# Weight pieces of an embedding and MLP kernel in the layout of their slots, loaded in two DMAs instead of four

## Chip, cores and metric

The kernel runs on one core of one Trainium2 chip. The metric is the device time of one execution in microseconds (us), the median of several runs. Engines are called TensorE (PE in the profile), VectorE (DVE), ScalarE (ACT), GpSimd (POOL) and SyncE (SP).

## The reference

2048 samples have 26 fields with 8 indices each into a table of 125000 rows of 64 floats. The 8 rows of a field are summed, which makes 1664 features per sample; three residual blocks and a head follow, all in fp32:

```python
pooled = emb_table[x].sum(axis=2)
feat = pooled.reshape(x.shape[0], -1)
for w1, b1, w2, b2 in (...):          # hidden widths 1024, 1024, 512
    h = jax.nn.relu(feat @ w1 + b1)
    feat = jax.nn.relu(h @ w2 + b2 + feat)
return jax.nn.sigmoid(feat @ lin_w + lin_b)
```

## The kernel before

The batch is worked off in nine passes: seven wide ones of 256 samples (two units of 128) and two narrow ones of 128. Samples lie on the partitions when rows are fetched and pooled, and on the free axis when they are multiplied, so each chunk of two fields (128 features, 13 chunks) is turned by TensorE in between.

**Rows of the table.** GpSimd fetches most of them: `gather` issues for each field and unit 8 indirect DMAs (line 233), each of 128 rows of 256 bytes, into one of 12 slots of `rows`. Before a field it waits until the field twelve earlier is pooled (`fields_pooled`). Of the last chunk GpSimd fetches half; the other half is lent to SP (field 0 of the chunk) and ScalarE (field 1), which read the row numbers into registers (line 193, 16 at a time) and issue one DMA of 256 bytes for each row: 512 per unit, in 32 batches of 16 (line 567 for SP, 482 for ScalarE), into `shared`. VectorE sums the 8 rows of a field with one reduction (line 293), the fields strictly in order; many of the next pass are pooled between the evacuations of this pass.

**Weights.** The six matrices do not stay in SBUF. They are cut into 12 pieces (`PIECES`, two for each matrix), which go round four slots of `weights` once in every pass, 34.5 MB. SP loads a piece in `PARTS` = 4 DMAs (`load_part`, line 545), each of some of the piece's 128-row blocks, out of the matrix in DRAM as it stands. `stage` is SP's whole order of work: it waits until the pass before is pooled, then takes the row batches one after the other (64 in a wide pass, 32 in a narrow one) and behind each batch issues as many weight parts as are due, spread evenly over the first 0.75 of the batches (over all of them in the first narrow stage). In the last stage all 48 parts thus go into 24 batches. The first part of a piece waits in `piece_used` until TensorE has used the piece that the slot held. Behind the last stage SP loads the eight pieces that the last pass still needs. SP also loads the indices (line 537).

**TensorE** runs one pass after the other: `first_matrix` (line 402) chunk by chunk as features become ready, then `later_matrix` (line 432) through the other five matrices, then the head (line 445). `piece_landed` makes it wait for a piece: it counts 16 for each of the `PARTS` parts on the slot's semaphore.

**ScalarE** issues its rows of a pass (`fetch`), then ends the pass before (`finish`: the sigmoid, the store of the result at line 490, and a wait for the store to land). Behind the store of the last but one pass it goes over to `help_last`: in the last pass it copies the turned chunks (line 498) and evacuates sums in VectorE's place.

Of the kernel before, what the change touches and what calls it, by code (L numbers as in the profile page):

```python
# [4 lines left out]

def build_rec(nc, r_x, table, w1s, b1s, w2s, b2s, lin_w, lin_b, out):
    F32 = mybir.dt.float32
    U8 = mybir.dt.uint8
    ALU = mybir.AluOpType  # L10
# [5 lines left out]
    P = 128  # L16
# [2 lines left out]
    FEATS = FIELDS * DIM  # L19
    CHUNKS = FEATS // P  # L20
    FPC = P // DIM
    BLOCKS = len(w1s)
    HC = [w.shape[1] // P for w in w1s]
    HMAX = max(HC)
    WIDE = 2
    NARROW_PASSES = 2
# [2 lines left out]
    WSLOTS = 4  # L29
# [34 lines left out]

    BAND_ALL = [band_start(PASSES, 1, f) for f in range(FPC)]

    matrices = [w for pair in zip(w1s, w2s) for w in pair]
    ROWS = [w.shape[0] // P for w in matrices]
    COLS = [w.shape[1] // P for w in matrices]  # L70
    PIECES = []
    for i, (rs, cs) in enumerate(zip(ROWS, COLS)):
        r_cut, c_cut = (rs + 1) // 2, (cs + 1) // 2
        PIECES += ([(i, 0, r_cut, 0, cs), (i, r_cut, rs, 0, cs)] if i == 0 else
                   [(i, 0, rs, 0, c_cut), (i, 0, rs, c_cut, cs)])
    PIECE_COUNT = len(PIECES)

    PARTS = 4
    assert PIECE_COUNT % WSLOTS == 0
    WSIZE = max((r1 - r0) * (c1 - c0) * P for _, r0, r1, c0, c1 in PIECES)  # L80

    HID = sum(HC)
    RES = BLOCKS * CHUNKS
    HID0 = [sum(HC[:i]) for i in range(BLOCKS)]

# [4 lines left out]

    OUT0 = [sum(COLS[1:i]) for i in range(2 * BLOCKS)]

# [18 lines left out]

    LATER = sum(r * c for r, c in list(zip(ROWS, COLS))[1:])

# [4 lines left out]
    with ctx:  # L118
# [9 lines left out]
        weights = sb("weights", [P, WSLOTS, WSIZE])  # L128
# [17 lines left out]
        PER_BANK = BANK // (WIDE * P)  # L146
        first_sum = pb("first_sum", [P, HC[0], WIDE * P])
        turned = pb("turned", [P, 2, BANK])
# [34 lines left out]
        def block_of(j, k, m):  # L183
            _, r0, _, c0, c1 = PIECES[j]
            at = ((k - r0) * (c1 - c0) + m - c0) * P
            return weights[:, j % WSLOTS, at:at + P]
# [80 lines left out]
        def _(dve):  # L267
# [30 lines left out]
            def one_pass(p, units, early, after, after_units):  # L298
# [10 lines left out]
                blocks = done = 0  # L309
                for i in range(2 * BLOCKS):  # L310
                    blk, down = i // 2, i % 2
                    for m in range(COLS[i]):
                        if down:
                            n = blk * CHUNKS + m
                            total = sums[:, (OUT0[i] + m) % 2, 0:N]
                            col = VEC0[BLOCKS + blk] + m
                            dve.wait_ge(feat_summed, p * RES + (n + 1))
# [13 lines left out]
                        if i:  # L331
                            blocks += ROWS[i]
                        if after is not None:
# [36 lines left out]
        def _(pe):  # L370
# [7 lines left out]
            def piece_landed(p, j):  # L378
                pe.wait_ge(weight_landed[j % WSLOTS],
                           p * (PIECE_COUNT // WSLOTS * PARTS * 16) + (j // WSLOTS + 1) * PARTS * 16)  # L380

# [7 lines left out]
            def first_matrix(p, units):  # L389
                N = units * P  # L390
                turn(p, units, 0)
                for k in range(CHUNKS):
# [4 lines left out]
                    pe.wait_ge(feat_copied, p * CHUNKS + (k + 1))  # L397
                    j = 0 if k < PIECES[1][1] else 1
                    if k == PIECES[j][1]:
                        piece_landed(p, j)  # L400
                    for m in range(HC[0]):
                        last = nc.tensor.matmul(  # L402
# [8 lines left out]
            def later_matrix(p, units, i):  # L411
# [8 lines left out]
                for j in (2 * i, 2 * i + 1):  # L420
                    piece_landed(p, j)
                    for m in range(PIECES[j][3], PIECES[j][4]):
# [3 lines left out]
                        elif i > 1 and m == 0:  # L426
                            pe.wait_ge(ready, before + (ROWS[i] - 1))
                        bank = (OUT0[i] + m) % 2
                        for k in range(ROWS[i]):
                            if m == 0:  # L430
                                pe.wait_ge(ready, before + (k + 1))
                            last = nc.tensor.matmul(sums[:, bank, 0:N], block_of(j, k, m),  # L432
                                                    inputs[:, k, 0:N], start=(k == 0),
                                                    stop=(k == ROWS[i] - 1))
                        last.then_inc(done, 1)
                        if i == 2 * BLOCKS - 1 and m >= HEAD_LAG:
                            head(p, units, m - HEAD_LAG)
# [25 lines left out]
        def _(act):  # L463
# [30 lines left out]
            def help_last(p):  # L494
# [4 lines left out]
                for i in range(2 * BLOCKS):  # L499
                    blk, down = i // 2, i % 2  # L500
                    for m in range(COLS[i]):
                        total = sums[:, (OUT0[i] + m) % 2, 0:P] if i else first_sum[:, m, 0:P]
# [28 lines left out]
        def _(sp):  # L531
# [6 lines left out]
                             src.rearrange("(u s) c -> s u c", s=P)).then_inc(done, 16)  # L538

            def load_part(j, part):  # L540
                i, r0, r1, c0, c1 = PIECES[j]
                a, z = (r0 + (r1 - r0) * n // PARTS for n in (part, part + 1))
                width = (c1 - c0) * P
                to = weights[:, j % WSLOTS, (a - r0) * width:(z - r0) * width]
                sp.dma_start(to.rearrange("p (k c) -> p k c", k=z - a),  # L545
                             matrices[i].rearrange("(k p) c -> p k c", p=P)[:, a:z, c0 * P:c1 * P]
                             ).then_inc(weight_landed[j % WSLOTS], 16)

            def piece_used(p, j):
# [19 lines left out]
            def stage(p, units, after, after_units, before, over):  # L569
# [4 lines left out]
                sp.sem_inc(sp_fetch_begun, 1)  # L574
                parts = (WSLOTS if before is None else PIECE_COUNT) * PARTS
                loaded = 0
# [30 lines left out]
                    next_part(PASSES - 1, j, part)  # L607

_INS = ["r_x", "emb_table", "w1_0", "b1_0", "w2_0", "b2_0", "w1_1", "b1_1", "w2_1", "b2_1",  # L610
        "w1_2", "b1_2", "w2_2", "b2_2", "lin_w", "lin_b"]

# [19 lines left out]
```

## Time and profile before

| | us |
|---|---|
| median of 3 runs | 4126.12 (4124.73 to 4128.4) |
| the profiled execution | 4124.86 |
| its span in the profile | 4123.0 |
| TensorE busy (matmul) | 2119.0 |
| GpSimd busy | 3020.0 |
| VectorE busy | 806.8 |

The profile is one execution. Its page gives busy time for each engine, but the instructions that issue DMAs from SP and ScalarE count as no busy time, and neither does the 0.3 us between two gathers of GpSimd. An instruction of the timeline stands with its start, its time, its engine and line, what it writes and reads, and in brackets how long the engine had been idle and what ended that. Rows of one kind that follow each other are merged with their count (x16), and then the time reaches from the start of the first to the end of the last.

### The profile page before, as it was taken

The page shows a single profiled execution, that of the slowest core. Times are in us where ns is not written, and L with a number is a line of the kernel's source. Part 1 is how long each engine was busy: PE and PEld are TensorE (multiplying, and loading weights), DVE is VectorE, ACT ScalarE, POOL GpSimd, SP SyncE. Part 2 cuts the span into 40 slices and gives each one's busy share as a digit, 9 for nine tenths or more (in the row PEclk, how much of TensorE's full clock was granted, in tenths as well). Part 3 has the DMA queues.
Part 4 walks back from the last instruction along what each step waited for, and adds up shares of the span by engine and source line. Part 5 has one row for each costly group of instructions (what it writes and reads, how often), then busy time and mean ns, then how long its engine had stood idle before and what let it go on. Part 6 is the DMA issues. An engine that isn't in the chain of part 4 may idle for free.

```text
span 4123.0 us, 61874 instructions
## 1 busy us (share of the span) xinstructions
PE 2119.0 (51%) x9803; PEld 1776.0 (43%) x9803; DVE 806.8 (20%) x1356; ACT 33.4 (1%) x89; POOL 3020.0 (73%) x3206
## 2 busy tenths in 40 slices
PE   0021296513964159541686317843187611996629
PEld 0020285412853048431574216732176411876529
DVE  0111121211212122121221112211122211232211
ACT  0000000000000000000000000000000000000001
POOL 7777777777777777777777777777777777777760
PEclk9965698756987579775897658976598755998769
DMA  3332254532545225452344524444244442556545
GB/s 65 68 70 45 29 153 91 133 69 44 149 87 142 53 65 136 88 148 38 85 126 99 137 29 103 114 111 118 28 126 105 119 96 28 172 145 201 176 124 182
DMA packets 272628, 422.18 MB, mean 102 GB/s; under 512 B 99955, under 2 KB 129988, under 8 KB 272196
## 3 DMA queue, kind: packets, MB, share of 16 engines
q1 hardware_dynamic: 148640, 310.57, 25.5%
q0 software_dynamic: 102400, 105.06, 14.1%
q10 hardware_dynamic: 21156, 2.24, 1.9%
q14 instruction: 339, 2.78, 0.2%
q8 instruction: 93, 1.52, 0.1%
HBM read 417.57 MB, written 0.01 MB: 101 GB/s over the span
## 4 chain that ended last, share of the span: by engine, by line
POOL 40%; SPq 30%; issue 20%; PE 5%; DMA 4%; DVE 1%; POOLq 0%; ACT 0%; DVEq 0%
POOL rows L233 38%; SPq L567 22%; SPq L193 6%; PE sums L432 4%; POOL shared L233 2%; SPq L545 2%; DMA weights<-in_w 2%; PE first_sum L402 1%; DMA rows<-in_emb_table,idx_a 1%; DVE pooled L293 1%; DMA shared<-in_emb_table,idx_b 1%; DMA rows<-in_emb_table,idx_b 0%; PE first_sum L445 0%; POOLq L256 0%; POOLq L257 0%
## 5 line engine op out<-in xcount | busy, mean ns | idle before, releaser
L233 POOL DMA_INDIRECT rows<-in_emb_table,idx_a x1792 | 1690.8, 944 | 549.6 <-issue 545.6
L233 POOL DMA_INDIRECT rows<-in_emb_table,idx_b x1280 | 1207.7, 944 | 390.7 <-issue 388.8
L432 PE MATMUL sums<-hidden,weights 128*128 128x256 f32 (+1 forms) x4680 | 975.8, 369 | 194.4 <-DMA weights<-in_w 194.0
L432 PEld LDWEIGHTS sums<-hidden,weights 128*128 128x128 f32 x4680 | 834.5, 198 | 336.8 <-issue 235.1
L385 PE MATMUL turned<-ident,pooled 128*128 128x128 f32 x208 | 56.8, 363 | 1266.7 <-DVE pooled L293 1216.9
L402 PE MATMUL first_sum<-feat,weights 128*128 128x256 f32 (+1 forms) x1872 | 487.7, 426 | 374.5 <-DVE feat L307 226.6
L293 DVE TENSOR_REDUCE pooled<-rows 128x64 f32<-128x512 f32 x384 | 387.0, 1016 | 1492.5 <-DMA rows<-in_emb_table,idx_b 1241.9
L432 PE MATMUL sums<-feat,weights 128*128 128x256 f32 (+1 forms) x2808 | 576.9, 369 | 144.0 <-DMA weights<-in_w 144.0
L432 PEld LDWEIGHTS sums<-feat,weights 128*128 128x128 f32 x2808 | 506.3, 199 | 213.0 <-issue 149.1
L402 PEld LDWEIGHTS first_sum<-feat,weights 128*128 128x128 f32 x1872 | 397.3, 236 | 445.8 <-issue 195.1
L385 PEld LDWEIGHTS turned<-ident,pooled 128*128 128x128 f32 x208 | 30.8, 175 | 1290.7 <-DVE pooled L293 1233.2
L318 DVE SCALAR_TENSOR_TENSOR sums<-sums,vecs,feat 128x256 f32<-128x256 f32 (+1 forms) x351 | 162.4, 463 | 861.9 <-PE sums L432 859.3
L328 DVE TENSOR_SCALAR hidden<-sums,vecs 128x256 f32<-128x256 f32 (+1 forms) x96 | 44.8, 467 | 576.1 <-PE sums L432 576.1
L233 POOL DMA_INDIRECT shared<-in_emb_table,idx_b x128 | 120.8, 943 | 39.0 <-issue 39.0
L323 DVE TENSOR_SCALAR feat<-sums 128x256 f32<-128x256 f32 (+1 forms) x312 | 127.2, 408 | 10.7
L307 DVE COPY feat<-turned 128x256 f32<-128x256 f32 (+1 forms) x104 | 41.5, 400 | 204.9 <-PE turned L385 204.9
L445 PE MATMUL first_sum<-feat,vecs 128*1 128x256 f32 (+1 forms) x234 | 63.5, 359 | 1.1 <-DVE feat L323 0.2
L293 DVE TENSOR_REDUCE pooled<-shared 128x64 f32<-128x512 f32 x32 | 32.4, 1015 | 136.2 <-DMA shared<-in_emb_table,idx_b 106.3
L487 ACT ACT_TABLE_LOAD x6 | 7.7, 1283 | 3439.1 <-issue 3439.1
L328 DVE TENSOR_SCALAR hidden<-first_sum,vecs 128x256 f32<-128x256 f32 (+1 forms) x64 | 26.4, 462 | 9.8 <-PE first_sum L402 9.8
L445 PEld LDWEIGHTS first_sum<-feat,vecs 128*1 128x1 f32 x234 | 10.7, 81 | 37.2 <-issue 27.6
L505 ACT ACTIVATE feat<-sums 128x128 f32<-128x128 f32 x39 | 10.8, 277 | 53.8 <-DVE sums L318 53.8
(17 smaller groups left out, 20.4 us busy)
## 6 DMA issues: line engine op xcount, KB each, us to landing
shared<-in_emb_table SPq DMA_DIRECT2D x8192, 0.2 KB
shared<-in_emb_table ACTq DMA_DIRECT2D x8192, 0.2 KB
weights<-in_w SPq DMA_DIRECT2D x126, 768.0 KB
weights<-in_w SPq DMA_DIRECT2D x63, 1024.0 KB
weights<-in_w SPq DMA_DIRECT2D x72, 896.0 KB
weights<-in_w SPq DMA_DIRECT2D x90, 384.0 KB
rows<-in_emb_table,idx_a POOLq DMA_INDIRECT x1792
weights<-in_w SPq DMA_DIRECT2D x45, 512.0 KB
```

The lines of the kernel that those rows point to most:

```text
L193: _, vals = nc.values_load_multi_w_load_instructions(lent_at[f][q:q + 1, bass.ds(start, QUARTERS * lent(units, u, f))], engines=[engine], ...
L233: return pool.indirect_dma_start(out=to[:, at * DIM:(at + 1) * DIM], out_offset=None, in_=table, in_offset=bass.IndirectOffsetOnAxis(ap=id ...
L293: nc.vector.tensor_reduce(out=pooled[:, g, u, f * DIM:(f + 1) * DIM], in_=source.rearrange("p (b d) -> p d b", b=BAG), axis=AX_X, op=ALU.a ...
L318: nc.vector.scalar_tensor_tensor(out=total, in0=total, scalar=vecs[:, col:col + 1], in1=feat[:, m, 0:N], op0=ALU.add, op1=ALU.add).then_in ...
L323: nc.vector.tensor_scalar_max(feat[:, m, 0:N], total, 0.0).then_inc(feat_ready, 1)
L328: nc.vector.tensor_scalar(out=hidden[:, m, 0:N], in0=total, scalar1=vecs[:, col:col + 1], scalar2=0.0, op0=ALU.add, op1=ALU.max).then_inc( ...
L385: last = nc.tensor.transpose(turned[:, k % 2, u * P:(u + 1) * P], pooled[:, k, u, :], ident[:, :])
L402: last = nc.tensor.matmul(first_sum[:, m, 0:N], block_of(j, k, m), feat[:, k, 0:N], start=(k == 0 and m % PER_BANK == 0), stop=(k == CHUNK ...
L432: last = nc.tensor.matmul(sums[:, bank, 0:N], block_of(j, k, m), inputs[:, k, 0:N], start=(k == 0), stop=(k == ROWS[i] - 1))
L445: last = nc.tensor.matmul(first_sum[0:1, 0, 0:N], vecs[:, col:col + 1], feat[:, k, 0:N], start=(k == 0), stop=(k == CHUNKS - 1))
L545: sp.dma_start(to.rearrange("p (k c) -> p k c", k=z - a), matrices[i].rearrange("(k p) c -> p k c", p=P)[:, a:z, c0 * P:c1 * P]).then_inc( ...
L567: sp.dma_start(lent_home(u, 0, j, q, b), row_of(at[n])).then_inc(sp_landed[u][j], 16)
```

## The change

The host now cuts the matrices into the 12 pieces and lays each one out as its slot holds it: `piece_j` is an array of 128 rows, and row p holds everything that partition p of the slot gets. The kernel takes these twelve arrays in place of the six matrices. `PARTS` is 2 instead of 4: a part is one half of the blocks of a piece, and its DMA takes 128 runs of 6 to 16 KB, where a DMA before took 128 runs of 1 to 4 KB for each block that it held. SP's `stage` computes from `PARTS` how many parts are due behind each batch, so the two parts of a piece go to where the second and the fourth of its four went, or to the same batches in the last stage, where two stood behind each. TensorE's waits count 2 x 16 for each piece. `blocks_of` and `cut_pieces` are the old cutting, moved out so that the host can call it. The rest of the program stays.

```diff
--- before.py
+++ after.py
@@ -4,7 +4,24 @@
 from itertools import product
 
 
-def build_rec(nc, r_x, table, w1s, b1s, w2s, b2s, lin_w, lin_b, out):
+def blocks_of(shapes):
+
+    return [r // 128 for r, _ in shapes], [c // 128 for _, c in shapes]
+
+
+def cut_pieces(shapes):
+
+    pieces = []
+    for i, (rs, cs) in enumerate(zip(*blocks_of(shapes))):
+        r_cut, c_cut = (rs + 1) // 2, (cs + 1) // 2
+        pieces += ([(i, 0, r_cut, 0, cs), (i, r_cut, rs, 0, cs)] if i == 0 else
+                   [(i, 0, rs, 0, c_cut), (i, 0, rs, c_cut, cs)])
+    return pieces
+
+
+def build_rec(nc, r_x, table, shapes, piece_data, b1s, b2s, lin_w, lin_b, out):
+
+
     F32 = mybir.dt.float32
     U8 = mybir.dt.uint8
     ALU = mybir.AluOpType
@@ -19,8 +36,8 @@
     FEATS = FIELDS * DIM
     CHUNKS = FEATS // P
     FPC = P // DIM
-    BLOCKS = len(w1s)
-    HC = [w.shape[1] // P for w in w1s]
+    BLOCKS = len(b1s)
+    HC = [b.shape[0] // P for b in b1s]
     HMAX = max(HC)
     WIDE = 2
     NARROW_PASSES = 2
@@ -64,18 +81,11 @@
 
     BAND_ALL = [band_start(PASSES, 1, f) for f in range(FPC)]
 
-
-    matrices = [w for pair in zip(w1s, w2s) for w in pair]
-    ROWS = [w.shape[0] // P for w in matrices]
-    COLS = [w.shape[1] // P for w in matrices]
-    PIECES = []
-    for i, (rs, cs) in enumerate(zip(ROWS, COLS)):
-        r_cut, c_cut = (rs + 1) // 2, (cs + 1) // 2
-        PIECES += ([(i, 0, r_cut, 0, cs), (i, r_cut, rs, 0, cs)] if i == 0 else
-                   [(i, 0, rs, 0, c_cut), (i, 0, rs, c_cut, cs)])
+    ROWS, COLS = blocks_of(shapes)
+    PIECES = cut_pieces(shapes)
     PIECE_COUNT = len(PIECES)
 
-    PARTS = 4
+    PARTS = 2
     assert PIECE_COUNT % WSLOTS == 0
     WSIZE = max((r1 - r0) * (c1 - c0) * P for _, r0, r1, c0, c1 in PIECES)
 
@@ -538,12 +548,9 @@
                              src.rearrange("(u s) c -> s u c", s=P)).then_inc(done, 16)
 
             def load_part(j, part):
-                i, r0, r1, c0, c1 = PIECES[j]
-                a, z = (r0 + (r1 - r0) * n // PARTS for n in (part, part + 1))
-                width = (c1 - c0) * P
-                to = weights[:, j % WSLOTS, (a - r0) * width:(z - r0) * width]
-                sp.dma_start(to.rearrange("p (k c) -> p k c", k=z - a),
-                             matrices[i].rearrange("(k p) c -> p k c", p=P)[:, a:z, c0 * P:c1 * P]
+                _, r0, r1, c0, c1 = PIECES[j]
+                a, z = ((r1 - r0) * n // PARTS * (c1 - c0) * P for n in (part, part + 1))
+                sp.dma_start(weights[:, j % WSLOTS, a:z], piece_data[j][:, a:z]
                              ).then_inc(weight_landed[j % WSLOTS], 16)
 
             def piece_used(p, j):
@@ -607,8 +614,7 @@
                     next_part(PASSES - 1, j, part)
 
 
-_INS = ["r_x", "emb_table", "w1_0", "b1_0", "w2_0", "b2_0", "w1_1", "b1_1", "w2_1", "b2_1",
-        "w1_2", "b1_2", "w2_2", "b2_2", "lin_w", "lin_b"]
+_INS = ["r_x", "emb_table", "b1_0", "b2_0", "b1_1", "b2_1", "b1_2", "b2_2", "lin_w", "lin_b"]
 
 
 def kernel(**inputs):
@@ -619,14 +625,21 @@
     nc = bacc.Bacc("TRN2", target_bir_lowering=False, num_devices=1)
     arrays, aps = {}, {}
     for name in _INS:
-        a = np.ascontiguousarray(inputs[name if name == "r_x" else f"L0_rec_{name}"])
-        arrays[f"in_{name}"] = a
+        arrays[f"in_{name}"] = np.ascontiguousarray(inputs[name if name == "r_x" else f"L0_rec_{name}"])
+    matrices = [np.asarray(inputs[f"L0_rec_w{half}_{i}"]) for i in range(3) for half in (1, 2)]
+    shapes = [m.shape for m in matrices]
+    pieces = []
+    for j, (i, r0, r1, c0, c1) in enumerate(cut_pieces(shapes)):
+        blocks = matrices[i].reshape(-1, 128, shapes[i][1])[r0:r1, :, c0 * 128:c1 * 128]
+        pieces.append(f"piece_{j}")
+        arrays[f"in_piece_{j}"] = np.ascontiguousarray(blocks.transpose(1, 0, 2)).reshape(128, -1)
+    for name in _INS + pieces:
+        a = arrays[f"in_{name}"]
         aps[name] = nc.dram_tensor(f"in_{name}", a.shape, mybir.dt.from_np(a.dtype),
                                    kind="ExternalInput").ap()
     out = nc.dram_tensor("out_0", (arrays["in_r_x"].shape[0], 1), mybir.dt.float32,
                          kind="ExternalOutput").ap()
-    build_rec(nc, aps["r_x"], aps["emb_table"],
-              [aps[f"w1_{i}"] for i in range(3)], [aps[f"b1_{i}"] for i in range(3)],
-              [aps[f"w2_{i}"] for i in range(3)], [aps[f"b2_{i}"] for i in range(3)],
+    build_rec(nc, aps["r_x"], aps["emb_table"], shapes, [aps[name] for name in pieces],
+              [aps[f"b1_{i}"] for i in range(3)], [aps[f"b2_{i}"] for i in range(3)],
               aps["lin_w"], aps["lin_b"], out)
     return run_bass_kernel_spmd(nc, [arrays], core_ids=[0]).results[0]["out_0"]
```

## Rows read from the trace of the kernel before

**Rows 1.** The page: its head, and the queue of weights and SP's rows.

```profile
span 4123.0 us, 61874 instructions
...
q1 hardware_dynamic: 148640, 310.57, 25.5%
```

**Rows 2.** The gathers of line 233: ns min/median/max; what ended GpSimd's idle time (us, times).

```profile
L233 POOL DMA_INDIRECT rows<-in_emb_table,idx_a x1792: 940/944/1099, 4.2 to 3889.2; - x200
...
  DVE pooled L293: 5.8, 19
```

**Rows 3.** Timeline of a wide handover: start us, us, engine, what, [idle before].

```profile
2283.86 5.78 PE L402 MATMUL first_sum<-feat,weights 128*128 128x256 f32 x16 [9.38 <-DMA weights<-in_w]
...
2290.24 1.02 DVE L293 TENSOR_REDUCE pooled<-rows 128x64 f32<-128x512 f32 x1
...
2311.98 0.95 POOL L233 DMA_INDIRECT rows<-in_emb_table,idx_b  x1 [0.30 <-issue]
```

**Rows 4.** Timeline, from the pass before into the last stage.

```profile
3740.45 0.40 SPq L545 DMA_DIRECT2D weights<-in_w  x1
...
3747.85 0.92 SPq L545 DMA_DIRECT2D weights<-in_w  x2
...
3749.29 0.94 POOL L233 DMA_INDIRECT shared<-in_emb_table,idx_b  x1 [0.30 <-issue]
...
3753.97 1.01 DVE L293 TENSOR_REDUCE pooled<-shared 128x64 f32<-128x512 f32 x1 [7.72 <-DMA shared<-in_emb_table]
...
3756.12 1.01 DVE L293 TENSOR_REDUCE pooled<-shared 128x64 f32<-128x512 f32 x1 [1.14 <-DMA shared<-in_emb_table,idx_b]
...
3758.51 7.56 ACTq L482 DMA_DIRECT2D shared<-in_emb_table  x17
```

**Rows 5.** Timeline of SP alone: a wide pass, then the last stage.

```profile
2365.25 34.77 SPq L567 DMA_DIRECT2D shared<-in_emb_table  x84
...
3764.05 0.93 SPq L545 DMA_DIRECT2D weights<-in_w  x2
3766.27 5.16 SPq L567 DMA_DIRECT2D shared<-in_emb_table  x16
3771.49 0.93 SPq L545 DMA_DIRECT2D weights<-in_w  x2
...
3910.88 8.10 SPq L567 DMA_DIRECT2D shared<-in_emb_table  x16
...
3957.87 0.97 SPq L545 DMA_DIRECT2D weights<-in_w  x2
```

**Rows 6.** A gather's landing in the chain; then the timelines of GpSimd and VectorE.

```profile
2001.12 2.45 DMA shared<-in_emb_table,idx_b
...
3449.64 0.94 POOL L233 DMA_INDIRECT rows<-in_emb_table,idx_b  x1 [0.30 <-issue]
...
3462.94 1.01 DVE L293 TENSOR_REDUCE pooled<-rows 128x64 f32<-128x512 f32 x1 [7.90 <-DMA rows<-in_emb_table,idx_b]
```

**Rows 7.** Timeline of ScalarE at the end of its row copies.

```profile
3986.41 0.43 ACT L498 COPY feat<-turned 128x128 f32<-128x128 f32 x2 [9.83 <-DMA out<-prob]
```

**Rows 8.** Timeline where the last pass joins: TensorE, VectorE, TensorE.

```profile
4008.00 3.74 PE L402 MATMUL first_sum<-feat,weights 128*128 128x128 f32 x32
...
4014.28 1.93 DVE L293 TENSOR_REDUCE pooled<-shared 128x64 f32<-128x512 f32 x2 [18.53 <-DMA shared<-in_emb_table]
...
4017.10 3.79 PE L402 MATMUL first_sum<-feat,weights 128*128 128x128 f32 x16 [0.36 <-ACT feat L498]
```

**Rows 9.** Windows: length, busy us (count) of PE, PEld, DVE, ACT, POOL, PEclk, DMA share, GB/s.

```profile
4017.00:4021.00 4.00, 3.90 (x18) 3.90 (x19) 0.00 (x0) 2.00 (x8) 0.00 (x0) 0.50 1.02 392
4021.00:4030.00 9.00, 9.00 (x78) 9.00 (x78) 1.43 (x4) 1.65 (x6) 0.00 (x0) 0.94 1.05 385
4030.00:4060.00 30.00, 30.00 (x271) 30.00 (x271) 3.23 (x9) 4.33 (x14) 0.00 (x0) 1.00 0.79 292
```

**Rows 10.** Waits of SP from 3750 us on: us in total, times, longest us.

```profile
SPq L545 <- PE sums L432: 58.0, 6, 10.9
```

## The prediction

> **What bounds the kernel now.** I read four views in this order: the page, the waits, the timeline where one pass hands over to the next, and the chain and windows of the last 130 us. The page gives a span of 4123.0 us and shows that the queue of the weights moves 310.57 MB [rows 1]. No engine is full: what bounds is a queue of instructions. GpSimd's gathers take 944 ns each with 0.30 us between two of them [rows 2, 3]. There are 3200 of them, and 3200 x 1.248 us = 3994 us; the first starts at 4 us, so this line alone fills the span up to about 4000 us, and it waited for VectorE 5.8 us in all [rows 2]. Nothing that only helps the weights arrive can shorten this part. The reader should therefore look for two things: whether the change can make GpSimd wait (loss), and what happens in the 123 us behind its last gather (the only room for a gain).
>
> The margin of GpSimd: in a wide pass TensorE waits 9.38 us for weights ahead of the first matrix, and VectorE, which evacuates for it in order, falls behind with pooling. The tightest place is the field whose gathers start at 2311.98. It needs the slot of the field twelve earlier, and that was pooled by the reduction of 2290.24 + 1.01 = 2291.25 us [rows 3]. The margin is 20.7 us; all six wide passes with such a handover show it alike.
>
> The end: the last stage (both sequencers copy the lent rows of the last pass) starts when the pass before is wholly pooled, at 3757.1 us [rows 4]. From there two lines run. Line A: ScalarE issues its 512 rows from 3758.51 to its store at 3976.6 (3986.41 - 9.83), 218.1 us, waits 9.83 us for that store to land (its own queue is behind), and only then, at 3986.41, copies for TensorE [rows 4, 7]. TensorE works off the eleven waiting chunks and is done with them at 4008.00 + 3.74 = 4011.74 us [rows 8]. Line B: SP issues its 512 rows with 48 weight parts between them and ends at about 4013 us; VectorE begins to pool the last chunk at 4014.28, after 18.53 us of waiting for SP's rows, and TensorE starts the last chunk at 4017.10 [rows 8]. Behind that TensorE is busy nearly all of the time, 30.00 of 30.00 us in one window [rows 9]. So B is last, but A stands only 4 to 5 us behind it.
>
> **The change part by part.** 1. Issues removed from SP: 24 in each pass and at most 24 in a stage. Two parts in one batch cost 0.93 us, one part 0.40 us, so 0.53 us is saved where two stood together [rows 4, 5]. I take the new, larger part at 0.40 us too, since a part is one instruction either way; its ends are 0.40 and 0.93 us (as dear as the two). In the last stage this is 24 x 0.53 = 12.7 us of line B: a batch of 16 rows takes 7.44 us with two parts [rows 5] and would take 6.9.
>
> 2. SP's stalls. When big weight pieces pass, a batch's 16 row issues take 8.10 us instead of 5.16 [rows 5]; some ten batches of the last stage show this, about 20 us together. I read it as the DMA queue being full. The bytes stay the same, so I take nothing for it; if the count of descriptors is what fills the queue, up to 20 us more leave line B. This matters little, since A takes over long before.
>
> 3. Start of the last stage. The last lent gather of the pass before starts at 3749.29 and is pooled at 3756.12, 6.83 us later, because SP was still issuing rows and two weight parts at 3747.85; the row ahead of it waited 7.72 us for SP's rows as well [rows 4]. In wide passes, where SP is done long before, the same landing takes 2.45 us [rows 6]. That stage has 48 parts in 32 batches, half of the batches with two; now it has 24 in 24 of the batches. SP issues 24 parts fewer at 0.4 to 0.5 us and so is done 10 to 12 us earlier, at about 3736 us, and its queue is drained by 3749. Gain 6.83 - 2.45 = 4.4 us for both lines; ends 0 and 4.4.
>
> 4. Line A. The rows themselves are not touched, so 218.1 us stays. Its wait for the store (9.83 us) is the backlog of the rows' queue. SP's weights now end near 3753 + 24 x 6.9 = 3919 us instead of 3958.8 [rows 5], so at ScalarE's store both sequencers have pushed rows at their full pace (84 in 34.77 us, 6.6 us a batch [rows 5]) for 50 us. In such a stretch of a wide pass, with no weights, a gather takes 3462.94 - 3449.64 = 13.3 us to land [rows 6], so the rows alone make a backlog larger than this store saw. I take 2.5 us longer for the store (ends 0 and +4), and TensorE begins its chunks 4.4 - 2.5 = 1.9 us earlier, done at 4009.8.
>
> 5. Line B now: SP ends at 4013 - 4.4 - 12.7 = 3996 us or earlier. GpSimd's last gather stands at about 3999 and lands 2.5 to 6 us later, two reductions of 1.0 us follow: the last chunk is pooled between 4003.6 and 4007. SP's first tail load (of piece 4) is no longer queued behind its rows and may meet that last gather; this is in the 6 us. All of it lies under TensorE's chunks up to 4009.8, so line A is last.
>
> 6. The join. TensorE no longer stands still from 4011.74 to 4017.10. The stop also dropped its clock: the window of 4017 to 4021 shows 0.50, which is 1.2 GHz, where it showed 1.00 (2.4 GHz) later [rows 9], and the last chunk's 16 matmuls took 3.79 us [rows 8] where two chunks back to back took 3.74 [rows 8], 1.87 each. New: a turn and a copy, about 0.75 us, and 1.9 us of matmuls, 2.65 us instead of 4020.89 - 4011.74 = 9.15, so 6.5 us less. The window behind it still shows 0.94 [rows 9] over 9 us, about 0.5 us lost, also gained. Together 7.0 us.
>
> 7. The weights' transfers: in a wide pass a piece comes in two halves, the second half issued in the same batch as the last quarter was. Half a piece takes longer to land than a quarter: 1 MB more over 16 engines at 18.5 bytes per ns each (worked out in rival (c) from the page) is 3.5 us, an estimate. But SP reaches that batch earlier: 36 batches with 18 issues less of 0.4 us are 7 us. Net between -7 and +4 us for TensorE's wait of 9.38, against the margin of 20.7 us [rows 3]: nothing. If this cover went (pieces more than 20 us late), each wide pass would lose what exceeds it. In the tail SP waits for TensorE (58.0 us in six waits [rows 10]), not the other way, so loads of any form there are covered. ScalarE's and GpSimd's own issues are untouched. No wait is added.
>
> Sum: -4.4 + 2.5 - 7.0 = -8.9 us. The profiled execution took 4124.86 us (span 4123.0), so it would be 4116.0; the median of the runs is 1.3 us above that execution, so 4117.2 us, 0.22% less.
>
> **Rivals.** *(a) The queue, not SP, sets the pace.* The engine that carries all single-row copies is behind (13.3 us), and the issues saved turn into stalls. For it: stalls of 3 us exist already. Against: they stand only beside the big pieces. Then the start gains 2 instead of 4.4, the store waits 4 longer, B ends about 4009: the end gains 2 to 5 us, 4121 to 4126.
>
> *(b) The backlog is made of descriptors.* Weight descriptors fall from 1 to 4 KB each to 6 to 16 KB. If their count is what holds up the rows, the store lands in 2.5 us as undisturbed gathers do, and line A gains 7.3 + 2.5 us more than in the sum: 4107.
>
 A pass has 24 x 8 = 192 of them on the engine of the rows, 34.5 MB / 16 / 192 = 11 KB each; at the 25% of 16 engines' time that 310.57 MB took [rows 1] this is 18.5 bytes per ns, so 0.6 us each. While weights pass (115 us), ScalarE issues 115 / 0.43 = 270 rows. One turn per 0.6 + 0.1 us serves 165; the other 105 wait for 0.2 us each, 20 us, of which the gaps between parts absorb a part. It decides from 9 us on: ScalarE's 218.1 + 9.8 us would be over 237. Whole, it gives 4117 + 20 = 4137, and 4130 with half of it absorbed. Against: ScalarE's batch took 218.1 / 32 = 6.8 us with weights passing beside most of them, and SP's takes 6.6 us with none [rows 4, 5, 7], so weights hardly slow a row queue today.
>
> **How the numbers follow.** A measurement of this kernel tells 0.2% from no change, 8.3 us, so "faster" is below 4117.9. My case holds 0.65 with its own range 4111 to 4121 (start 0 to 4.4, store 0 to +4, join 7.0); 0.42 of this is below the bound. (a) and (d) 0.15 together, (b) 0.08, (c) 0.12. Faster 0.42 + 0.08 = 0.50, same 0.23 + 0.15 = 0.38, slower 0.12. The range goes from (b)'s 4107 to 4128, which leaves out (c) and a little more.
>
> **What would show it.** Issues of weights 216 instead of 432, at 0.4 us; GpSimd's waits for VectorE still some 6 us; the last stage starting near 3752.8; ScalarE's store near 3972 and its wait of 10 to 14 us; VectorE's wait of 18.53 for SP's rows gone; TensorE without a stop ahead of the last chunk, and a granted clock of 1.00 there. Wrong would be: issues dearer than 0.6 us, a stage start still at 3757, ScalarE's rows taking over 225 us, or GpSimd waiting in the wide passes.

## The result, and the profile after

The changed kernel takes 4165.26 us (4164.76 to 4166.52, 4 runs) against 4125.6 us for the one before: ratio 1.0095, 95% interval 1.0083 to 1.0108, so it is 39.7 us slower. I had forecast 4117.2 us with a range that ended at 4128.

The page of the changed kernel (packets, MB, share of the 16 engines' span for a queue), and below it the one line of the page before that answers to the last:

```profile
span 4162.9 us, 61658 instructions
...
q1 hardware_dynamic: 51872, 310.56, 23.3%
...
q10 hardware_dynamic: 21156, 2.24, 2.2%
```

```profile
q10 hardware_dynamic: 21156, 2.24, 1.9%
```

The bytes are the same as in [rows 1], and the queue of the weights needs less of the engines' time, 23.3% instead of 25.5%: long descriptors do move the weights more cheaply. But the queue of ScalarE's rows went from 1.9% to 2.2%, with the same rows: 0.019 x 16 x 4123 us = 1253 us against 0.022 x 16 x 4162.9 = 1465 us, a sixth more for each. This is the first sign of where the time goes.

GpSimd's line still ends near 4002 us. The handover of a wide pass in the changed kernel (timeline, answers to [rows 3]):

```profile
2303.01 5.83 PE L412 MATMUL first_sum<-feat,weights 128*128 128x256 f32 x16 [11.86 <-DMA weights<-in_piece]
...
2309.43 1.02 DVE L303 TENSOR_REDUCE pooled<-rows 128x64 f32<-128x512 f32 x1
...
2313.12 0.95 POOL L243 DMA_INDIRECT rows<-in_emb_table,idx_b  x1 [0.30 <-issue]
```

TensorE gets its first piece 19.2 us later than before (2303.01 against 2283.86). The field at 2313.12 needs the reduction that ends at 2309.43 + 1.02 = 2310.45: a margin of 2.7 us is left of 20.7 (1.5 us in two of the other passes). So GpSimd does not wait in the wide passes, by a hair.

The way into the last stage (answers to [rows 4]):

```profile
3751.11 0.94 POOL L243 DMA_INDIRECT shared<-in_emb_table,idx_b  x1 [0.30 <-issue]
...
3762.60 5.09 SPq L574 DMA_DIRECT2D shared<-in_emb_table  x16
...
3767.74 0.36 SPq L553 DMA_DIRECT2D weights<-in_piece  x1
...
3779.87 1.93 DVE L303 TENSOR_REDUCE pooled<-shared 128x64 f32<-128x512 f32 x2 [24.11 <-DMA shared<-in_emb_table]
...
3783.18 5.58 ACTq L492 DMA_DIRECT2D shared<-in_emb_table  x16
```

GpSimd issues its last lent gather at 3751.11, 1.8 us later than before. But SP is still issuing rows at 3762.60 + 5.09 = 3767.7, 20 us later than before, and they land 12 us after that. VectorE waited 24.11 us for them, and the last stage starts at 3781.8 instead of 3757.1.

SP alone (answers to [rows 5]): a part in a wide pass, then a part and the batch behind it in the last stage.

```profile
2363.79 4.27 SPq L553 DMA_DIRECT2D weights<-in_piece  x1
...
3929.02 0.36 SPq L553 DMA_DIRECT2D weights<-in_piece  x1
3930.71 10.68 SPq L574 DMA_DIRECT2D shared<-in_emb_table  x16
```

In the last stage a part costs 0.36 us, where I had 0.40, and the 16 rows behind it 10.68 us, where 8.10 was a bad case before and 5.16 the normal one. In the wide passes the issue of a part itself stalls, here 4.27 us.

ScalarE at the end of its rows (answers to [rows 7]), and the durations of its 8192 row issues (ns min/median/max), before and after:

```profile
4017.79 0.24 ACTq L500 DMA_DIRECT2D out<-prob  x1
4034.08 0.43 ACT L508 COPY feat<-turned 128x128 f32<-128x128 f32 x2 [16.32 <-DMA out<-prob]
```

```profile
L482 ACTq DMA_DIRECT2D shared<-in_emb_table x8192: 222/228/691, 21.0 to 3975.9; - x200
```

```profile
L492 ACTq DMA_DIRECT2D shared<-in_emb_table x8192: 222/227/2684, 21.1 to 4017.0; - x200
```

From 3783.18 to 4017.79 are 234.6 us, where it took 218.1, though ScalarE issues nothing else and nothing about its rows was changed. One issue of a row of 256 bytes now waits up to 2.7 us, and the store behind them 16.32 us instead of 9.83.

The join and its windows (answer to [rows 8, 9]), and SP's waits (answers to [rows 10]):

```profile
4053.33 2.00 DVE L303 TENSOR_REDUCE pooled<-shared 128x64 f32<-128x512 f32 x2 [52.79 <-DMA shared<-in_emb_table]
...
4055.14 3.74 PE L412 MATMUL first_sum<-feat,weights 128*128 128x128 f32 x32
...
4059.34 2.05 PE L412 MATMUL first_sum<-feat,weights 128*128 128x128 f32 x16 [0.35 <-ACT feat L508]
```

```profile
4059.00:4063.00 4.00, 3.66 (x32) 3.67 (x33) 0.00 (x0) 2.44 (x9) 0.00 (x0) 1.00 0.93 340
4063.00:4072.00 9.00, 9.00 (x83) 9.00 (x82) 1.79 (x5) 1.39 (x5) 0.00 (x0) 1.00 0.85 357
```

```profile
SPq L553 <- PE sums L442: 64.7, 6, 11.7
```

Here the forecast came true: the last chunk follows 0.5 us behind the others, at 2.05 us instead of 3.79, with a granted clock of 1.00. Its rows came late too: SP issued the last of them at 4051.9 instead of 4013.0, and the chunk was pooled at 4055.3, 3.6 us before TensorE was done with the eleven chunks at 4058.88. VectorE still waited for SP's rows (52.79 us), but nothing waited for VectorE.

The difference, all from the timelines: start of the last stage +24.7 us, ScalarE's rows +16.5, its store +6.5, join (4058.88 to 4061.39 against 4011.74 to 4020.89) -6.6, the rest behind it -0.6, ScalarE's first copy to the end of TensorE's eleven chunks (25.3 us before, 24.8 after) -0.5; together +40.0, and the spans differ by 39.9.

### The profile page after: what moved, and what is told of

It reads as the page before. It is cut to its first block, busy times and chain, and to the rows that moved or that the text cites. A ratio compares the mean times of both kernels' runs of the same rounds, so it can differ in the third digit from the quotient of the medians.

```text
span 4162.9 us, 61658 instructions
## 1 busy us (share of the span) xinstructions
PE 2140.1 (51%) x9803; PEld 1789.6 (43%) x9803; DVE 805.2 (19%) x1356; ACT 33.1 (1%) x89; POOL 3022.4 (73%) x3206
## 3 DMA queue, kind: packets, MB, share of 16 engines
q1 hardware_dynamic: 51872, 310.56, 23.3%
## 4 chain that ended last, share of the span: by engine, by line
SPq 55%; POOL 18%; issue 18%; ACTq 5%; PE 3%; DMA 2%; DVE 0%; POOLq 0%; ACT 0%; DVEq 0%
SPq L574 39%; POOL rows L243 17%; SPq L203 10%; SPq L553 5%; ACTq L492 4%; PE sums L442 2%; DMA shared<-in_emb_table 1%; ACTq L203 1%; POOL shared L243 1%; PE first_sum L412 1%; DMA rows<-in_emb_table,idx_b 0%; DMA out<-prob 0%; DVE pooled L303 0%; SPq L547 0%; PE first_sum L455 0%
## 5 line engine op out<-in xcount | busy, mean ns | idle before, releaser
L442 PE MATMUL sums<-hidden,weights 128*128 128x256 f32 (+1 forms) x4680 | 991.8, 373 | 288.3 <-DMA weights<-in_piece 288.3
L442 PEld LDWEIGHTS sums<-hidden,weights 128*128 128x128 f32 x4680 | 845.3, 200 | 437.3 <-issue 332.9
```

## The experiments

Every run is compared with runs of the kernel before on the same chip (4124.15 us beside the first four, 4125.56 beside the next four, 4128.42 beside the last four), so the ratios are what to compare. Four explanations stood at the start:

- **size**: a long descriptor (a run that a DMA engine moves as one) holds up the single-row copies, which I took to pass one DMA engine together with a sixteenth of the weights;
- **bunching**: half a piece at a time instead of a quarter;
- **issues**: SP's rows come faster and crowd that engine;
- **layout**: the new arrays are read more slowly, 128 rows that lie 12 to 28 KB apart.

### 1. Fewer parts alone

```diff
-    PARTS = 4
+    PARTS = 2
```

in the kernel before.

> The kernel before with PARTS = 2 and nothing else: the matrices as they stand, descriptors of 1 to 4 KB, 24 DMAs a pass. If large descriptors hold up the single-row copies (theory of size), this run has none and is as fast as before or gains the 9 us of my forecast: 4116 to 4127 us, last stage starting near 3753. If half a piece at once is the harm (theory of bunching), or the rows that now come faster (theory of issues), it is as slow as the changed kernel, about 4165 us.

Measured: 4123.24 us, ratio 1.0000 (0.9990 to 1.0009). Start of the last stage, ScalarE's store and what waits for it:

```profile
3761.06 1.93 DVE L293 TENSOR_REDUCE pooled<-shared 128x64 f32<-128x512 f32 x2 [10.58 <-DMA shared<-in_emb_table]
...
3982.49 0.24 ACTq L490 DMA_DIRECT2D out<-prob  x1
3992.89 0.43 ACT L498 COPY feat<-turned 128x128 f32<-128x128 f32 x2 [10.44 <-DMA out<-prob]
```

Bunching and issues are not the cause of the 40 us. But the gain of my forecast isn't there either: the last stage starts at 3763.0, 6 us later than before, not 4 earlier. I read it as the last part, now half a piece, standing in SP's queue ahead of the last rows. The loss at the start is paid back by the join, where the last chunk is pooled (4017.1) just before TensorE is done with the eleven others (4017.9), and no longer keeps it waiting. This is the mechanism of rival (a), issues saved that turn into stalls; its numbers (a start 2 us earlier, an end 2 to 5 us earlier) did not come.

### 2. The new layout in four parts

```diff
-    PARTS = 2
+    PARTS = 4
```

in the changed kernel.

> The changed kernel with PARTS = 4: the host's layout, 48 DMAs a pass of 128 descriptors of 3 to 8 KB. Theory of size: half the descriptor size, so about half of the 40 us, 4140 to 4150 us. Theory of bunching or of issues: everything is back, 4124 to 4128 us. Theory of layout (the new arrays are read more slowly): as slow as the changed kernel, 4165 us.

Measured: 4139.66 us, ratio 1.0037 (1.0023 to 1.0051).

```profile
3763.96 1.93 DVE L303 TENSOR_REDUCE pooled<-shared 128x64 f32<-128x512 f32 x2 [10.06 <-DMA shared<-in_emb_table]
...
3985.95 0.24 ACTq L500 DMA_DIRECT2D out<-prob  x1
3999.34 0.43 ACT L508 COPY feat<-turned 128x128 f32<-128x128 f32 x2 [13.42 <-DMA out<-prob]
```

As many parts as before and descriptors of 3 to 8 KB: slower than before by 0.37%, about 15 us, at the lower bound of what size expected (4140). Bunching and issues expected it all back.

### 3 and 4. The same two parts in shorter runs

The host stores each piece as blocks of 128 rows of one run, so that the slot receives the same bytes in the same two DMAs, out of memory that is contiguous for each of them:

```diff
-        arrays[f"in_piece_{j}"] = np.ascontiguousarray(blocks.transpose(1, 0, 2)).reshape(128, -1)
+        flat = blocks.transpose(1, 0, 2).reshape(128, -1)
+        run = next(r for r in range(512, 0, -128) if flat.shape[1] % r == 0 and flat.shape[1] // r >= 2)
+        arrays[f"in_piece_{j}"] = np.ascontiguousarray(flat.reshape(128, -1, run).transpose(1, 0, 2))
...
-                sp.dma_start(weights[:, j % WSLOTS, a:z], piece_data[j][:, a:z]
+                to = weights[:, j % WSLOTS, a * run:z * run]
+                sp.dma_start(to.rearrange("p (k c) -> p k c", k=z - a),
+                             piece_data[j][a:z].rearrange("k p c -> p k c")
```

(512 floats are 2 KB; 256 in run 4.)

> The changed kernel, two DMAs a piece, arrays laid out by the host and contiguous for each DMA, but stored as blocks of 128 rows of at most 2 KB, so that a descriptor is 2 KB (1 KB for two pieces) instead of 6 to 16 KB; bytes, issues and places in the slots as in the changed kernel. Theory of size: 4112 to 4127 us. Theories of bunching and of issues: about 4165 us. Theory of layout: above 4140 us.

> As the run with 2 KB descriptors, with 1 KB. Theory of size: at or below the run with 2 KB, down to 4110 us, unless the greater number of descriptors (some 220 more for each engine and pass against 2 KB) costs what the shorter turns give; then a few us above it. Theories of bunching and issues: about 4165 us as well.

Measured with 2 KB: 4122.39 us, ratio 0.9996 (0.9986 to 1.0005). The cut of the bytes into descriptors differs from the changed kernel, and with it where the runs lie in DRAM (run 9 takes that alone) and by up to 2 KB for each partition where the halves meet; the 40 us are gone. Its last stage, with VectorE's last two fields at the end:

```profile
3760.07 1.93 DVE L303 TENSOR_REDUCE pooled<-shared 128x64 f32<-128x512 f32 x2 [12.74 <-DMA shared<-in_emb_table]
...
3981.36 0.24 ACTq L500 DMA_DIRECT2D out<-prob  x1
3990.86 0.43 ACT L508 COPY feat<-turned 128x128 f32<-128x128 f32 x2 [9.53 <-DMA out<-prob]
...
4010.38 1.99 DVE L303 TENSOR_REDUCE pooled<-shared 128x64 f32<-128x512 f32 x2 [13.74 <-DMA shared<-in_emb_table]
```

Measured with 1 KB: 4171.40 us, ratio 1.0100 (1.0077 to 1.0123). The four executions lie between 4153.3 and 4174.3 us, further apart than in any other run. This I had expected at a few us above the 2 KB run at most. The page and the waits show another loss:

```profile
q1 hardware_dynamic: 323744, 310.56, 25.7%
...
PE first_sum L412 <- DMA weights<-in_piece: 125.7, 8, 19.2
...
POOL rows L243 <- DVE pooled L303: 36.0, 10, 7.3
```

Here it is mainly the wide passes: TensorE waits 125.7 us in eight waits for weights ahead of the first matrix, up to 19.2 us in one, and GpSimd, which never waited for VectorE for more than 0.3 us at a time, waits up to 7.3 us, 36.0 us in all. The seventh pass is wholly pooled at 3536.3 instead of 3503.0; the stage before the last adds some 12 us. Many short descriptors are a loss of their own. Which part of the path runs out with 323744 packets was not tried.

### 5. Hardly any bytes

Behind the first stage each weight DMA of the changed kernel moves 512 bytes for each partition (one DMA 2 KB), so TensorE multiplies with old weights; issues and waits are all there.

```diff
+                if little:
+                    a, z = (a, a + P) if (j, part) != (5, 1) else (z - 4 * P, z)
                 sp.dma_start(weights[:, j % WSLOTS, a:z], piece_data[j][:, a:z]
```

> The changed kernel, but behind the first stage each weight DMA moves 512 bytes for each partition instead of 6 to 16 KB (one DMA 2 KB); issues, waits and order stay, and the products are computed with old weights, so the result is not the reference's. Theory of size (the time on the shared engines while long descriptors pass holds up SP's and ScalarE's rows): SP's rows of a wide stage take about 440 us instead of 487, the last stage starts near 3753 and its rows end by 3985, total 4100 to 4112 us. Rival (the rows are slow by themselves, or the fewer issues crowd them): the last stage still starts behind 3770 and the total stays above 4150 us.

Measured: 4111.06 us, ratio 0.9965 (0.9952 to 0.9977).

```profile
3753.12 1.01 DVE L303 TENSOR_REDUCE pooled<-shared 128x64 f32<-128x512 f32 x1 [3.85 <-DMA shared<-in_emb_table,idx_b]
...
3973.49 0.24 ACTq L500 DMA_DIRECT2D out<-prob  x1
3976.62 0.43 ACT L508 COPY feat<-turned 128x128 f32<-128x128 f32 x2 [3.15 <-DMA out<-prob]
...
4003.00 1.01 DVE L303 TENSOR_REDUCE pooled<-shared 128x64 f32<-128x512 f32 x1 [3.81 <-DMA shared<-in_emb_table,idx_b]
```

The last stage starts at 3754.1, ScalarE's rows take from 3755.51 to 3973.49, 218 us, its store lands in 3.15 us, and the last chunk waits only for GpSimd (3.81 us). So it is the passing of the weights that holds up the rows. Their price in the changed kernel is 54 us; in the kernel before it is at most 14, since this run also has the changed kernel's fewer issues. It also refutes, for the last stage, the reason that I gave for a longer wait of the store: there, rows at full pace from both sequencers, with hardly any weights, make no backlog. In a wide pass, whose rows are issued for twice as long, they do. This is the place of [rows 6] in this run, GpSimd's gathers and VectorE's reductions of their fields:

```profile
3440.88 0.94 POOL L243 DMA_INDIRECT rows<-in_emb_table,idx_b  x1 [0.30 <-issue]
...
3450.87 0.94 POOL L243 DMA_INDIRECT rows<-in_emb_table,idx_b  x1 [0.30 <-issue]
```

```profile
3451.37 1.01 DVE L303 TENSOR_REDUCE pooled<-rows 128x64 f32<-128x512 f32 x1 [6.58 <-DMA rows<-in_emb_table,idx_b]
...
3453.51 1.02 DVE L303 TENSOR_REDUCE pooled<-rows 128x64 f32<-128x512 f32 x1 [0.80 <-DMA rows<-in_emb_table,idx_b]
```

The first gather, issued 2 us behind SP's last row, took 10.5 us until its field was reduced, and the one ten us later 2.6 us. So most of the 13.3 us of [rows 6] is no work of the weights.

The traces also record each descriptor with its start and duration, and so show the backlog itself. Median time from the issue of one of ScalarE's 512 rows of the last stage to the start of its transfer:

| run | us |
|---|---|
| hardly any bytes | 0.9 |
| 2 KB (run 3) | 6.2 |
| kernel before (1 to 4 KB) | 6.8 |
| 4 KB (run 10) | 7.1 |
| 6 to 8 KB (run 7) | 10.0 |
| changed kernel (6 to 16 KB) | 13.6 |

### 6. Long descriptors in the wide passes alone

Both layouts lie in DRAM; the wide stages load the long runs, the narrow stages and the tail those of 2 KB.

```diff
+    LARGE_IN = {2: True, 1: False}
...
-                            next_part(before, loaded // PARTS, loaded % PARTS)
+                            next_part(before, loaded // PARTS, loaded % PARTS, LARGE_IN[units])
```

> Both layouts lie in DRAM: the wide stages load with descriptors of 6 to 16 KB as in the changed kernel, the two narrow stages and the tail with 2 KB. If the wide passes cost nothing, since GpSimd does not wait there (its margin falls to 1.5 us but stays above zero), the time is that of the run with 2 KB descriptors, 4120 to 4126 us. If the long descriptors cost time in the wide passes too, it lies at 4135 us or above.

Measured: 4125.46 us, ratio 1.0000 (0.9990 to 1.0010).

```profile
3759.99 1.93 DVE L305 TENSOR_REDUCE pooled<-shared 128x64 f32<-128x512 f32 x2 [10.58 <-DMA shared<-in_emb_table]
...
POOL rows L245 <- DVE pooled L305: 6.4, 19, 0.9
```

Seven of nine passes with long descriptors cost nothing that can be measured. GpSimd waits 6.4 us in all for VectorE, where it was 5.8, but once for 0.9 us: the margin is used up. The whole loss of the change lies in the two narrow stages, where the time of SP's and ScalarE's rows is not covered by GpSimd's gathers.

### 7. 6 to 8 KB in two parts

As runs 3 and 4, with runs of at most 2048 floats:

```diff
-        run = next(r for r in range(512, 0, -128) if flat.shape[1] % r == 0 and flat.shape[1] // r >= 2)
+        run = next(r for r in range(2048, 0, -128) if flat.shape[1] % r == 0 and flat.shape[1] // r >= 2)
```

> Two DMAs a piece, runs of 6 to 8 KB for all pieces: between the 2 KB run (4122 us) and the changed kernel (4165 us, 6 to 16 KB). Theory of size, loss in proportion to the length of a descriptor: 4138 to 4150 us, near the run with four parts of 3 to 8 KB (4139.7). If the number of DMAs counted beside the size, clearly above that one, near 4160.

Measured: 4151.30 us, ratio 1.0063 (1.0046 to 1.0080).

```profile
3769.14 1.93 DVE L303 TENSOR_REDUCE pooled<-shared 128x64 f32<-128x512 f32 x2 [19.54 <-DMA shared<-in_emb_table]
...
3992.56 0.24 ACTq L500 DMA_DIRECT2D out<-prob  x1
4010.50 0.43 ACT L508 COPY feat<-turned 128x128 f32<-128x128 f32 x2 [17.97 <-DMA out<-prob]
```

Start at 3771.1, store at 3992.56, landed 17.97 us later. It lies between 2 KB and the changed kernel, a little above my band for size; two parts are 11 us dearer than four parts of 3 to 8 KB. The descriptors here are longer too (6 to 8 KB throughout), and three pieces come as parts of one run and of two, so these are not told apart. The runs lie packed in DRAM as in run 3, and the loss is there all the same.

### 8. 2 KB in four parts

As run 3, with

```diff
-    PARTS = 2
+    PARTS = 4
```

and at least four runs for a piece, which all have.

> 2 KB descriptors and four DMAs a piece: the smaller bunches let SP's rows through between the parts, at 0.5 us more issue time for each pair. If bunching is what made SP's stalls grow from 23 to 31 us when two parts replaced four, this gives the start of the last stage back (near 3757 instead of 3762) and lies at 4116 to 4122 us, below both. If the issue time counts more, 4122 to 4126.

Measured: 4126.93 us, ratio 1.0000 (0.9991 to 1.0010). Smaller bunches gained nothing. The last stage started at 3760.1, 2 us sooner than in run 3, but SP took 253.5 us for its rows and parts instead of 245.5, as twelve issues of a part now stalled, for up to 2.9 us each.

### 9. 2 KB out of rows that lie far apart

```diff
+        padded = np.zeros((128, flat.shape[1] // run, run + 32), np.float32)
+        padded[:, :, :run] = flat.reshape(128, -1, run)
...
-                             piece_data[j][a:z].rearrange("k p c -> p k c")
+                             piece_data[j][:, a:z, 0:run]
```

> 2 KB descriptors and two DMAs a piece, but out of arrays in which the 128 rows lie 13 to 30 KB apart, nearly as in the changed kernel: 128 bytes of padding stand behind each run of 2 KB (1 KB for two pieces), so that two runs cannot become one descriptor. Theory of size: as the run with 2 KB descriptors from packed arrays, 4120 to 4126 us. Theory of layout (the distance between the rows in DRAM is what hurts): about 4165 us.

Measured: 4127.39 us, ratio 0.9997 (0.9988 to 1.0007), the same as from packed arrays. Rows that lie far apart cost nothing with short descriptors (this run), and packed arrays do not help with long ones (run 7). Layout is out; what remains is the length of a descriptor.

### 10. 4 KB in two parts

As run 7, with `range(1024, 0, -128)`: seven pieces get runs of 4 KB, one of 3.5, two of 2 and two of 1 KB.

> Runs of 4 KB (2 KB for two pieces, 1 KB for two, 3.5 KB for two). The curve so far with two DMAs a piece: 1 KB 4171, 2 KB 4122, 6 to 8 KB 4151, 6 to 16 KB 4165 us. Theory of size, linear between 2 and 8 KB: 4125 to 4132 us. If what SP pays for many descriptors still falls from 2 to 4 KB as fast as the turns get longer: 4118 to 4123 us.

Measured: 4131.36 us, ratio 1.0006 (0.9997 to 1.0015). The curve with two DMAs a piece is, as ratios to the kernel before and named by the longest run that was allowed: 1 KB 1.0100, 2 KB 0.9996, 4 KB 1.0006, 6 to 8 KB 1.0063, 6 to 16 KB 1.0095. It is flat from 2 to 4 KB, where the kernel before stands for most of its bytes, and rises on both sides.

### 11 and 12. Weights earlier in the stage before the last

The parts of that stage are spread over 0.9 of its batches, in the 2 KB kernel (v1) and in the kernel before (v0).

```diff
-            stage(WIDE_PASSES, 1, WIDE_PASSES + 1, 1, WIDE_PASSES - 1, 1)
+            stage(WIDE_PASSES, 1, WIDE_PASSES + 1, 1, WIDE_PASSES - 1, 0.9)
```

> The 2 KB run, and the stage ahead of the last spreads its parts over the first 0.9 of its batches, not over all, so that SP's last rows are not queued behind a part. Theory: the last stage starts at 3753 to 3756 instead of 3762 us and the end moves with it, as ScalarE's line is last there: 4114 to 4119 us. Rival: TensorE is not yet done with the pieces, SP waits in piece_used, and nothing is gained, 4122 to 4130 us.

> The kernel before with the same 0.9, four parts. The last stage starts near 3753 to 3755 instead of 3757, and SP's rows, which are last there, end up to 4 us earlier: 4119 to 4125 us. It shows how much of the run before this one is due to the weights' time and how much to the 2 KB descriptors in two parts.

Measured: v1 4126.84 us, ratio 0.9995 (0.9986 to 1.0005); v0 4134.39 us, ratio 1.0015 (1.0006 to 1.0024). Both miss. v1's last stage starts at 3761.8, as in run 3, and SP now waits 9.3 us for TensorE to be done with two pieces: the rival named for it. In v0:

```profile
3765.70 1.93 DVE L293 TENSOR_REDUCE pooled<-shared 128x64 f32<-128x512 f32 x2 [13.38 <-DMA shared<-in_emb_table]
...
SPq L545 <- PE sums L432: 12.5, 3, 9.4
```

SP now waits 12.5 us for TensorE to be done with the pieces, where the kernel before did not wait in this stage, with its rows still to be issued behind that wait, and the last stage starts at 3767.6, 10 us later. No version that computes the right result was found that beats the kernel before by more than its measurement tells.

## Why the prediction was wrong, point by point

**What bounds the kernel** was right: 3200 gathers fill the time to about 4000 us in both kernels, and the wide passes stayed without effect (run 6). It was a near thing. Step 7 put TensorE's wait for its first piece between 7 us less and 4 us more and the cover at 20.7 us; the piece came 19.2 us later and the cover shrank to 2.7 us, and to 1.5 in other passes.

**Step 1, issues saved:** the size was right (0.36 us a part in the last stage). It did not reach the end: in run 1, where nothing else changes, SP took 249.2 us from its first row of the last stage to its last instead of 254.4, so 5 of the 12.7 us arrived and most of the rest became stalls. In the changed kernel it took 268.6 us.

**Step 2, stalls unchanged since the bytes are unchanged:** this is the step that failed first. The bytes stayed and a bad batch went from 8.10 to 10.68 us. I had named the count of descriptors and the bytes as the two things that could fill the queue, and not the length of one. Fewer and longer descriptors made it worse; run 4 shows that more and shorter ones can too.

**Step 3, the last stage 4.4 us earlier** (ends 0 and 4.4): it came 24.7 us later. Even with short descriptors it came 6 us later (run 1), so the bound "no later than before" had no ground: I took the rows' queue as drained since SP is done with issuing, while the bigger parts stand in that queue ahead of the rows. With hardly any bytes it came at 3754.1 (run 5), close to my 3752.8. The sum was right for a queue that has no backlog.

**Step 4, line A:** "the rows are not touched, so 218.1 us stays" failed by 16.5 us, and the store waited 16.32 us instead of 12.3. I counted ScalarE's instructions and left out that their transfers queue beside the weights: with hardly any weight bytes a row starts 0.9 us after its issue, beside the long descriptors 13.6 us (run 5).

**Step 5, line B:** it missed by more than line A. I had SP done at 3996 us or earlier and the last chunk pooled by 4007; SP issued its last row at 4051.9 and the chunk was pooled at 4055.3. That line A was last, by 3.6 us, is in part luck: both lines came late by nearly 50 us.

**Step 6:** given that, the join gave 6.6 + 0.6 us where 6.5 + 0.5 were worked out.

**Rival (c)** is the one that happened, with 0.12 of the chance and 4130 to 4137 us; the time was 4165. Its point of decision was 237 us for ScalarE's rows and store together: they took 250.9. Its estimate of up to 20 us for line A came near what was measured, 16.5 + 6.5 = 23 us. What it left out is that the stage before is held up in the same way and starts the last one 24.7 us late: it priced one of the two narrow stages. My evidence against it, that ScalarE's batch of 6.8 us is close to SP's 6.6 us without weights, was taken at 1 to 4 KB and says nothing of 6 to 16 KB. It also compared issue times, which do not show how long a row stands in the queue. The rule of the Trainium skill, page "DMA: Bandwidth & Descriptors", section "Queues, rings and completion order", that an engine goes from one queue to the next only at the ends of packets, is of the right kind: the loss that it pointed to is there. The descriptor records point to turns by whole descriptors. Where the next of ScalarE's rows was already queued, the time from the start of one row to the start of the next clusters at 0.2 to 0.3 us with 2 KB, 0.4 to 0.5 with 4 KB, 0.6 to 0.8 with 6 to 8 KB and 1.0 to 1.2 us in the changed kernel. One descriptor of 2, 4, 7 and 12 KB took 0.08, 0.16, 0.27 and 0.46 us, so these gaps are about two of them and 0.1 us, shorter turns than packets of several descriptors would give. The records do not name the DMA engine, so this is a strong hint and no proof. Shown are the length of a descriptor as the cause (runs 3, 7, 9, 10), the passing bytes as its condition (run 5), the rows' wait in the queue as the way (the table in run 5) and the two narrow stages as its place (run 6).

## What to carry to other kernels

Where many tiny copies and bulk loads share the DMA engines, the bulk loads' descriptors have a best length, here 2 to 4 KB: longer ones move their own bytes more cheaply and hold up the tiny copies of every queue, also those of another sequencer, and shorter ones bring the weights late. "This engine's instructions are not touched" is no reason to leave its time as it is, if its transfers share the DMA engines with what was touched. And a saving in issue time on a sequencer counts only if the queue behind it is not full: look at how long a row issue takes beside a bulk load, and how long a row stands between issue and start, before counting.

## What the runs showed of the hardware

- With the same bytes, DMAs and waits, the kernel was 1.0% slower with descriptors of 6 to 16 KB than with 2 KB, and 1.0% slower with 1 KB too.
- Single-row copies at the full pace of both sequencers come close to what their path takes. With hardly any weight bytes they started 0.9 us after their issue through the whole last stage and at least the first 100 us of every wide one; then, in all wide passes but one, they fell behind, by 2 to 8 us at the end; a gather took 10.5 us until its field was reduced at the end of such a pass, and 2.6 us once the rows had stopped. In the wide passes of the kernel before the wait was 7 to 9 us soon after the first weights and was still there 35 us behind the last ones (8.6 us near 2400, where it was 2.4 with hardly any bytes): what the weights put in is not worked off while the rows go on.
- The issue of one weight DMA took 0.36 us in the last stage and 4.27 us in a wide pass of the same kernel. In its wide passes the median is 0.39 us and a tenth take 4.05 us or more: what is above 0.4 us is a wait, which falls now on a part and now on a row.
